# State replicas of the last three slots of a cross network: broadcast DMAs and ScalarE copies in place of TensorE matmuls

## The edit

The replicas of slots 7, 8 and 9 are no longer made by TensorE. Each comes by four DMAs of 128x256 float32 (128 KB) from the state in SBUF, each row of the state read four times: two issued by SyncE for part v = 0 into a new tile `rep0_sb`, two by ScalarE for v = 1 into `rep_sb`, which GpSimd reads. ScalarE then copies both parts into the PSUM tile that VectorE reads, and VectorE waits for both copies. SyncE's transfers stand in its stream behind the loads of the top network's weights. The order of the ReLUs, products and matmuls is kept.

```diff
--- before.py
+++ after.py
@@ -45,7 +45,9 @@
 GATHERS_BEHIND = {8: (0, 1), 12: (0, 2), 16: (1, 1), 20: (1, 2), 24: (2, 1), 28: (2, 2)}
 
 
-REP_AFTER = {0: 3, 1: 0, 2: 0, 3: 1, 5: 3, 6: 2, 7: 1, 8: 1}
+REP_AFTER = {0: 3, 1: 0, 2: 0, 3: 1, 5: 3}
+
+REP_BY_DMA = (7, 8, 9)
 REP_AT_START = {5}
 POOL_TILES = {5: 4, 6: 6, 7: 6, 8: 6, 9: 6}
 POOL_FROM = 5
@@ -145,6 +147,7 @@
         w_sb = [None, sb("w1_sb", [128, 2, T, K]), sb("w2_sb", [128, 2, T, K])]
         state = [[sb(f"state{l}_{c}", [128, HALF[c]]) for c in range(NC)] for l in range(3)]
         rep_sb = [sb(f"rep_sb{i}", [128, cols(i)]) if pooled(i) else None for i in range(NS)]
+        rep0_sb = {i: sb(f"rep0_sb{i}", [128, cols(i)]) for i in REP_BY_DMA}
         prod = sb("prod", [128, RING, UNIT])
         prod_pool = sb("prod_pool", [128, POOL_RING, UNIT])
         prod0 = sb("layer0_prod", [128, PRODUCTS * MAXC])
@@ -209,6 +212,8 @@
         state_ready = [sem(f"state_ready{l}") for l in range(3)]
         rep_by_pe = sem("rep_by_pe")
         rep_copied = sem("rep_copied")
+        rep_in = {i: [sem(f"rep_in{i}_{v}") for v in range(2)] for i in REP_BY_DMA}
+        rep_in_psum = sem("rep_in_psum")
         unit_ready = sem("unit_ready")
         unit_used = sem("unit_used")
         pool_ready = sem("pool_ready")
@@ -255,7 +260,20 @@
 
         def copied(eng, i):
 
-            eng.wait_ge(rep_copied, i - POOL_FROM + 1)
+            if i in REP_BY_DMA:
+                eng.wait_ge(rep_in[i][1], 2 * 16)
+            else:
+                eng.wait_ge(rep_copied, i - POOL_FROM + 1)
+
+        def load_rep(eng, i, v):
+
+            l, c = SLOTS[i][0] - 1, SLOTS[i][1]
+            eng.wait_ge(state_ready[l], c + 1)
+            for a in range(2):
+                at = K * a + M * v
+                src = state[l][c][at:at + M, None, :].to_broadcast([M, Q, HALF[c]])
+                dst = (rep_sb if v else rep0_sb)[i][:, HALF[c] * a:HALF[c] * a + HALF[c]]
+                eng.dma_start(dst, src).then_inc(rep_in[i][v], 16)
 
         block = ctx.enter_context(nc.Block())
 
@@ -303,6 +321,8 @@
             for src, dst in ((wt1, wt1_sb[:, :, :]), (wt1d, wt1d_sb[:, :]), (wt2, wt2_sb[:, :, :]), (bt2, bt2_sb[:, :]),
                              (wt3, wt3_sb[:, :]), (dense, dense_sb[:, :])):
                 sp.dma_start(dst, src).then_inc(top_in, 16)
+            for i in REP_BY_DMA:
+                load_rep(sp, i, 0)
             sp.wait_ge(y_taken, 1)
             sp.dma_start(out, y_sb).then_inc(out_done, 16)
             sp.wait_ge(out_done, 16)
@@ -400,7 +420,9 @@
                                                 wother_sb[:, :, :], ALU.add).then_inc(w0_ready, 1)
                     if i in L0_AT and L0_AT[i][0] == n:
                         layer0_products(L0_AT[i][1])
-                    if n == 0:
+                    if n == 0 and i in REP_BY_DMA:
+                        dve.wait_ge(rep_in_psum, 2 * (i - REP_BY_DMA[0]) + 2)
+                    elif n == 0:
                         dve.wait_ge(rep_by_pe, i + 1)
                         if pooled(i):
                             copied(dve, i)
@@ -477,6 +499,15 @@
                     act.wait_ge(rep_by_pe, i + 1)
                     dst = rep_sb[i][:, :].rearrange("p (a c) -> p a c", a=2)
                     nc.scalar.copy(dst, rep_at(i, 1)).then_inc(rep_copied, 1)
+
+            def rep_to_psum(i):
+
+
+                act.wait_ge(unit_ready, last_unit(i - 2) + 1)
+                for v in range(2):
+                    act.wait_ge(rep_in[i][v], 2 * 16)
+                    src = (rep_sb if v else rep0_sb)[i][:, :].rearrange("p (a c) -> p a c", a=2)
+                    nc.scalar.copy(rep_at(i, v), src).then_inc(rep_in_psum, 1)
 
             def spread_z(l, dst):
 
@@ -498,7 +529,13 @@
                     copy_rep(i + 1)
                 if i in L0_AT and not l0_first:
                     relu0(L0_AT[i][1])
+                if i + 1 == REP_BY_DMA[0]:
+                    load_rep(act, i + 1, 1)
+                if i + 1 in REP_BY_DMA:
+                    rep_to_psum(i + 1)
                 relu_slot(i)
+                if i + 2 in REP_BY_DMA[1:]:
+                    load_rep(act, i + 2, 1)
                 if i == NS - 2:
 
                     spread_z(0, z01_sb)
```

## The program it belongs to

```python
x0 = e                                     # [1024, 32, 16]
xk = x0
for W in (W0, W1, W2):                     # W: [32, 32 or 64, 64]
    xk = relu(einsum('bmd,bhd,mhk->bkd', x0, xk, W))
    outs.append(sum(xk, axis=2))
z = concatenate(outs, axis=1)              # [1024, 192]
h = maximum(concatenate([z, dense_ctx], axis=1) @ W_top1 + b_top1, 0)
h = maximum(h @ W_top2 + b_top2, 0)
y = h @ W_top3
```

## Where the time went without the edit

| what | value |
|---|---|
| median of 3 runs | 120.85 us (120.34 to 121.84) |
| profiled execution, time | 119.42 us |
| its span, slowest core | 117.6 us (cores: 110.3 to 117.6) |
| TensorE matmul / weight load busy | 104.7 us (89%) / 70.2 us (60%) |
| VectorE busy | 78.4 us (67%) |
| ScalarE busy | 15.2 us (13%) |
| GpSimd busy | 66.5 us (57%) |
| granted TensorE clock, 60 us to the end | 1.00 |
| DMA | 13.51 MB, mean 115 GB/s |

### Profiler output for the unedited kernel

One profiled execution on the slowest core, in us unless ns is written; L12 is line 12 of the kernel. 1 busy time (PEld: TensorE's weight loads), 2 busy tenths in 40 slices (PEclk: granted clock), 3 DMA queues, 4 the chain that ended last, 5 costly groups with the idle time before them and its releaser, 6 DMA issues. The chain is left out here.

```text
span 117.6 us, 2274 instructions; the slowest of 8 cores (110.3 to 117.6 us)
## 1 busy us (share of the span) xinstructions
PE 104.7 (89%) x928; PEld 70.2 (60%) x928; DVE 78.4 (67%) x94; ACT 15.2 (13%) x39; POOL 66.5 (57%) x50
## 2 busy tenths in 40 slices
PE   4996399987695898998998999899999999999993
PEld 4971366765484763784444646455666666666790
DVE  2040102904999747969998999999999995990211
ACT  0400251610000000100003102110111011010212
POOL 0076743727466475736600964996697896992000
PEclk9999859999999999999999999999999999999999
DMA  2991165169126993348951698065000000000000
GB/s 41 224 306 35 15 198 179 26 144 376 40 53 103 183 396 142 50 9 214 418 190 45 159 276 361 12 149 219 4 3 6 0 0 0 0 17 0 0 0 3
DMA packets 6800, 13.51 MB, mean 115 GB/s; under 512 B 2147, under 2 KB 3701, under 8 KB 6790
## 3 DMA queue, kind: packets, MB, share of 16 engines
q1 hardware_dynamic: 4886, 11.34, 29.2%
q10 hardware_dynamic: 880, 1.77, 5.3%
q0 software_dynamic: 1024, 0.26, 5.0%
HBM read 12.81 MB, written 0.52 MB: 113 GB/s over the span
## 5 line engine op out<-in xcount | busy, mean ns | idle before, releaser
L415 DVE TENSOR_TENSOR prod<-m_rep,rep 128x1024 f32<-128x1024 f32 (+1 forms) x54 | 58.0, 1134 | 7.9 <-DMA m_rep<-x_scratch 4.3
L585 PE MATMUL slot_acc<-prod,w_sb 128*64 128x256 f32 (+1 forms) x528 | 52.6, 333 | 4.8 <-issue 3.3
L321 POOL DMA_INDIRECT gath<-in_tables,rows_sb x32 | 31.6, 988 | 26.3 <-ACT state L460 12.7
L585 PEld LDWEIGHTS slot_acc<-prod,w_sb 128*64 128x64 f32 x528 | 32.6, 136 | 21.5 <-issue 8.7
L335 POOL TENSOR_TENSOR prod_pool<-m_rep,rep_sb 128x1024 f32<-128x1024 f32 x14 | 34.7, 2506 | 13.6 <-ACT rep_sb L479 11.4
L585 PE MATMUL slot_acc<-prod_pool,w_sb 128*64 128x256 f32 x112 | 14.5, 380 | 0.0
L378 DVE TENSOR_TENSOR layer_prod<-m_rep,x_rep 128x1024 f32<-128x1024 f32 (+1 forms) x6 | 10.9, 1847 | 3.4 <-DMA m_rep<-x_scratch 3.4
L460 ACT ACTIVATE state<-slot_acc 128x256 f32<-128x256 f32 (+1 forms) x10 | 3.4, 341 | 55.3 <-PE slot_acc L585 42.7
L585 PEld LDWEIGHTS slot_acc<-prod_pool,w_sb 128*64 128x64 f32 x112 | 8.0, 137 | 4.2 <-issue 0.3
L575 PE MATMUL rep<-state,early_sb 64*128 64x256 f32 (+1 forms) x80 | 9.7, 360 | 0.5 <-ACT state L460 0.5
L244 DVE COPY x_blocks<-gath 32x64 f32<-32x64 f32 x6 | 1.2, 195 | 11.1 <-DMA gath<-in_tables,rows_sb 11.0
(11 more groups left out here) (46 smaller groups left out, 41.9 us busy)
## 6 DMA issues: line engine op xcount, KB each, us to landing
m_rep<-x_scratch SPq DMA_DIRECT2D x6, 768.0 KB, 8.3
m_rep<-x_scratch SPq DMA_DIRECT2D x5, 512.0 KB, 6.9
m_rep<-x_scratch SPq DMA_DIRECT2D x4, 256.0 KB, 4.4
wt_sb<-in_wt SPq DMA_DIRECT2D x2, 512.0 KB
x_rep<-x_scratch SPq DMA_DIRECT2D x3, 256.0 KB, 4.9
early_sb<-in_early ACTq DMA_DIRECT2D x1, 544.0 KB, 5.4
w_sb<-in_w ACTq DMA_DIRECT2D x1, 512.0 KB
gath<-in_tables,rows_sb POOLq DMA_INDIRECT x32
```

Source lines behind the costliest of these rows:

```text
L321: pool.indirect_dma_start(out=gath[c][:, g, :], out_offset=None, in_=tables, in_offset=bass.IndirectOffsetOnAxis(ap=rows_sb[:, n:n + 1], a ...
L415: nc.vector.tensor_tensor(dst, src, state_rep, ALU.mult).then_inc(unit_ready, 1)
L585: last = nc.tensor.matmul(acc[i % 2][K * a:K * a + K, 0:h], w_sb[l][:, v, t0 + k, :], src[:, at:at + h], start=start and k == 0, stop=stop ...
```

## Timing with the edit

The changed kernel is slower by a little more than one per cent. Some executions show the cores of one die at a lower granted clock and take longer, so the ratio compares only executions without that, and on the chip of the first four experiments, where most of seven executions of the kernel before had it (119.07 to 132.18 us), no ratio is given.

What follows compares the result with a forecast made beforehand. TensorE alone was taken to bound 80 to 109.85 us. A loss of 1.9 us by slot 9 and a net gain of 0.7 us up to slot 7 summed to +1.2 us: 122.0 us, range 119.0 to 124.8.

Steps and rivals of the forecast that it cites:

- the landing: Arrival of slot 9's replica by four transfers of 512 KB in all: 4.5 to 6.3 us after the state.
- What bounds the stretch before: TensorE: From 80 us to 109.85 us the chain of waits is TensorE alone, 7.06 us per slot and 1.06 us per replication.
- Up to 3.2 us come off: Removing TensorE's three replications, for slots 7, 8 and 9, shortens its chain by up to 3.2 us.
- The products of slot 9 start about 6.3 us after the state instead of 3.0: At slot 9, landing and 0.59 us copies to PSUM make the way from state to products about 6.3 us, not 3.0.
- 16.9 us from the end of slot 7 to that of slot 9, a loss of 1.9: ReLU, 6.3 us way, three products, z copies and six TensorE units take 16.9 us instead of 15.0.
- Up to slot 7 a net gain of 0.7 us: Two removed replications are worth 2.1 us, but contention with top-weight loads starts VectorE 1 to 3 us later; net gain 0.7.
- The sum, +1.2 us: Loss of 1.9 us between the ends of slots 7 and 9, with a net gain of 0.7 us up to slot 7.
- The way to the other side: Replicas land within 3.5 us of their state, VectorE keeps its lead, most of 3.2 us stays: 118.2 us.

Runs made afterwards that it cites:

- the first four experiments: Changed kernel with transfers left out, slot 9 by TensorE, slot 7's transfers first, or z copy first: medians 118.79, 122.32, 121.04 and 120.58 us.

## Looking back

### Why the prediction was right, and which of its terms were off

The forecast was a small slowdown from 120.85 to 122.0 us; the measured medians of 20 runs are 121.44 and 122.9 us, ratio 1.0136. Two costs of the longer way through DMA more than cancelled the worth of the removed matmuls.

A slot here is one layer of one chunk of samples: 64 matmuls of TensorE on products that VectorE and GpSimd make from a replica of the last state. The z copy is VectorE's small copy of summed states for the top network; the top weights are that network's, loaded by DMA.

The main cause: the state's replica arrives later than TensorE's did, and TensorE runs out of products. With the transfers left out, so that the last slots compute from a replica that lies there already, and everything else of the change kept, the changed stretch (end of slot 5 to end of slot 9) took 32.59 us as a mean of the cores; with them it takes 35.69, and before the change it took 34.64. So the removed matmuls, copies and all, were worth 2.05 us and the transfers cost 3.1. Of these, 1.1 us come from the top weights' loads, which stand ahead of slot 7's replica on SyncE's queue and meet it on the DMA engines, and 1.3 us are lost at slot 9, whose late replica leaves VectorE's row of products and z copy to set the end; the other 0.7 us are the rest of the landing at slot 7.

Point by point:

- *What bounds the stretch before: TensorE.* Right. It was the whole chain from 80 us to 109.85 us, and every core had the same 34.64 us to 0.01 us.
- *Up to 3.2 us come off.* Of that 2.05 us could be had when replicas cost no transfer. The third replication's 1.06 us was not: by that run's trace slot 9 is then bound by VectorE, whose z copy (1.70 us there) stands between its products, and TensorE's weight loads waited 1.67 us; no run left out the transfers and moved the copy. In the run without transfers the part from the end of slot 7 to that of slot 9 took 15.24 us, not less than the 15.03 of before.
- *The products of slot 9 start about 6.3 us after the state instead of 3.0.* Right in mechanism, oversized: 5.5 us. The term that was mis-sized is the landing, 4.5 to 6.3 us in the forecast and 4.4 in the trace. It had 1.8 to 3.6 us of data time on top of 2.7; measured were 2.5 us of data, within that range, and 1.9 us around it in place of 2.7. A packet's 0.113 us, of which the forecast took half to all, fell to about 0.06 for rows of 1 KB: an estimate from ScalarE's queue, which grew from 880 packets at 5.3% of 117.6 us to 1,744 at 8.0% of 119.7 us. The guess of one or both copies behind the landing settled on both, 1.1 us. The Trainium skill, DMA: Bandwidth & Descriptors, section Anatomy of one DMA — SWDGE (gpsimd) path, has a fit of 2.0 us plus bytes over 436 GB/s for one transfer, made for GpSimd's; an estimate from it for 512 KB taken as one transfer is 3.2 us. The four transfers here are of another kind, from SyncE and ScalarE, each reading 32 partitions four times; they needed 4.4 us, with about 210 GB/s in the data part in place of 436, so the fit does not carry over to them.
- *16.9 us from the end of slot 7 to that of slot 9, a loss of 1.9.* Measured 16.57 (mean), a loss of 1.54. With slot 9's replica back on TensorE and the other two on DMA it took 15.04: the loss is slot 9's alone. With the z copy moved ahead of slot 9's first product it took 15.02. So this loss needs both: the late replica, which removes VectorE's lead, and the z copy behind it. The forecast had both in its sum. With both that copy and the top weights moved, two of the eight cores kept the loss (16.64 and 16.46 us): GpSimd was multiplying when the copy came, the copy took 1.83 and 1.98 us instead of 0.19, and it delayed the first product itself.
- *Up to slot 7 a net gain of 0.7 us; VectorE starts 1 to 3 us later there.* Measured 0.49 us gain as a mean, and a loss of 0.39 us on the slowest core, where VectorE started slot 7 10.95 us after the ReLU of slot 5 (86.41 - 75.46) against 8.26 before (83.58 - 75.32), 2.7 us later. The 0.7 was an estimate without a working. The contention with the top weights was named as the reason and is shown: with their loads moved behind the last replica ScalarE waited 4.39 to 4.69 us for slot 7's replica instead of 4.89 to 6.49, and this part took 17.98 us on six cores where it took 19.12, so they cost 1.1 us. The other two cores took 22.44 and 20.99 us, after an embedding load that came late ahead of the change. Moving only SyncE's two transfers ahead of the top weights brought 0.66.
- *The sum, +1.2 us.* The stretch grew by 1.05 us as a mean of the cores and by 1.82 us on the slowest core of the profiled execution; the time is set by the slowest core. That the mean comes so near is in part luck: the forecast had 0.36 us too much loss at slot 9 and 0.21 us too much gain ahead of it, and the two misses pull opposite ways.
- *The way to the other side: replicas within 3.5 us and most of 3.2 us kept.* The shortest wait of ScalarE for a replica in all these traces is 4.33 us. The run without transfers shows that even with none of that delay 2.05 us come off the stretch, where a time of 118.2 us needed 2.65.

The whole account, made of differences between runs, so that it must add up, from the run without transfers (32.54 us on its seven regular cores): + 1.14 us for the top weights at slot 7, + 0.68 us for the rest of the landing at slot 7 (17.98 - 17.30), + 1.33 us at slot 9 (16.57 - 15.24) = 35.69 us, the measured stretch.

### What to carry to other kernels

Work that is taken off the busiest engine is worth its time only if its replacement arrives before that engine's queue of inputs is empty: compare the new way from producer to consumer with the lead that the next engine in line has, not with the work removed. Here the lead was there at slot 8, whose transfers cost nothing, and missing at slots 7 and 9. Then look at what stands next to the late arrival: bulk loads on the same DMA engines, and small jobs in the stream of the engine that has just lost its lead, cost 1.1 and 1.55 us. With both moved the stretch took 33.04 us on six of eight cores, 1.6 us less than before the change; on the two cores where the small job met a busy GpSimd, its move gained nothing.

### What the runs showed of the hardware

- VectorE's copy of 64x64 float32 in SBUF took 1.36 us while GpSimd multiplied (1.70 us in the run without transfers), and 0.19 us when it ran while GpSimd was idle. Moved to a place where GpSimd had no gap it took 1.83 and 1.98 us. The Trainium skill, SBUF — State Buffer, section SBUF: two separate sides, states that VectorE's two-port operations and GpSimd share a port pair that the first to start holds for its whole instruction, the other being blocked; these durations agree with it. VectorE's 23 products from PSUM between 64 and 100 us of the kernel before took 1.21 to 1.22 us each, in GpSimd's gaps and beside its products alike.
- Four broadcast transfers of 128 KB with rows of 1 KB, SBUF to SBUF, half issued by each of two engines, took 4.4 us from issue to the waiting engine's start, with the engines 81 to 97% busy in the data part at 134 to 299 GB/s. Two issues held ScalarE's stream for 1.34 us.
- With the top weights' loads issued just ahead of a replica's four transfers, ScalarE waited 4.89 to 6.49 us for it; with these loads moved away, 4.39 to 4.69 us.
- Windows of 5 us in which TensorE was busy for 1.81, 2.25, 2.32 and 2.86 us were followed by one with a granted clock of 0.70, 0.66, 0.50 and 0.72, that is, in part at 1.2 GHz, on one core each. On three other cores windows with 1.87, 2.25 and 2.81 us busy were followed by 1.00. What tells them apart was not tested.
